# Transposing the second half of the first layer norm by DMA from ScalarE's queue

## The edit

Tiles 8 to 15 are no longer transposed by TensorE and copied by ScalarE. ScalarE issues, right after each of these norms, a transposing DMA from the normalised tile straight into `h1t`. These tiles have five buffers of their own (`hscr` 3 to 7) and a semaphore for each, on which TensorE's projection waits. The norms of tiles 10 to 15 move to other places in ScalarE's order: 10 and 11 at tile 7, then 12 to 15 at tiles 8 to 11, each behind the deviation of the tile after it.

```diff
+BY_DMA = 8
@@
 TR_AT = {0: (0,), 1: (1, 2)}
-TR_AT.update({tt: (tt + 1,) for tt in range(2, TT - 1)})
+TR_AT.update({tt: (tt + 1,) for tt in range(2, BY_DMA - 1)})
+
+NORM1_AT = {7: (10, 11), 8: (12,), 9: (13,), 10: (14,), 11: (15,)}
@@
-    hscr = [... for k in range(3)]
+    hscr = [... for k in range(8)]
@@
+    def h_tile(j):
+        return hscr[j % 3] if j < BY_DMA else hscr[3 + (j - BY_DMA) % 5]
@@
+        s_t1 = [sem(f"s_t1{k}") for k in range(5)]
@@ pe
-                t.wait_ge(s_tev, tt + 1)
+                if tt < BY_DMA:
+                    t.wait_ge(s_tev, tt + 1)
+                else:
+                    t.wait_ge(s_t1[(tt - BY_DMA) % 5], 16 * ((tt - BY_DMA) // 5 + 1))
@@ act
             def first_norm(j):
                 a.wait_ge(s_nb, j + 1)
-                if j >= 3:
+                if 3 <= j < BY_DMA:
                     a.wait_ge(s_tr, j - 2)
-                a.activation(hscr[j % 3][:, :], x_tile(j)[:, :], AF.Identity,
+                if j >= BY_DMA + 5:
+                    a.wait_ge(s_t1[(j - BY_DMA) % 5], 16)
+                a.activation(h_tile(j)[:, :], x_tile(j)[:, :], AF.Identity,
                              scale=rstd[:, j:j + 1], bias=nbias[:, j:j + 1]).then_inc(s_h1, 1)
+                if j >= BY_DMA:
+                    a.wait_ge(s_h1, j + 1)
+                    a.dma_start_transpose(bass.AP(h1t, 128 * j, [[16384, 128], [2048, 8], [1, 128]]),
+                                          h_tile(j)[:, :]).then_inc(s_t1[(j - BY_DMA) % 5], 16)
@@ act
             for tt in range(TT):
                 for j in TR_AT.get(tt, ()):
                     first_row(j)
+                for j in NORM1_AT.get(tt, ()):
+                    if j + 1 < TT:
+                        deviation(j + 1, 1, s_mv, j + 2, s_rs)
+                    first_norm(j)
```

More of the change, by code:

```diff
@@ L191, in _build_nc @@
     xring = [sb(f"xri{i}", [128, 1024], F32, AO + 4096 * i) for i in range(4)]
-    hscr = [sb(f"hs{k}", [128, 1024], BF16, AO + 16384 + 2048 * k) for k in range(3)]
+    hscr = [sb(f"hs{k}", [128, 1024], BF16, AO + 16384 + 2048 * k) for k in range(8)]
     wv = sb("wvsb", [128, 8192], BF16, WO)
```

## What the kernel has to compute

```python
x = x + attn(layernorm(x), Wq, Wk, Wv, Wo, bo)   # 16 heads of 64, rotary, causal
x = x + ffn(layernorm(x), W_r, W_k, W_v, mu_r, mu_k)
# per core x is 2048 x 1024 f32
# attn: q, k, v = h @ Wq, h @ Wk, h @ Wv; softmax(q k^T / 8) v; then @ Wo + bo
# ffn:  r = sigmoid(xr @ W_r^T); relu(xk @ W_k^T)^2 @ W_v^T, times r;
#       xr and xk mix each row with the row before it
```

## The kernel as it stood

| | |
|---|---|
| median of 3 runs | 625.04 us (624.83 to 625.54) |
| the profiled execution | 625.05 us, span of its slowest core 623.5 us |
| spans of the 8 cores | 620.9 to 623.5 us |
| PE (TensorE matmul) busy | 581.7 us, 93% of the span |
| ACT (ScalarE) busy | 406.0 us, 65% |
| DVE (VectorE) busy | 335.0 us, 54% |
| chain that ended last | PE 83%, DMA 5%, DVE 4%, issue 4%, ACT 2% |

### Its profile

How to read it: one execution, slowest core, us unless ns; L and a number is a source line. 1 busy time by engine, 2 the same in 40 slices (tenths; PEclk the granted TensorE clock), 3 DMA queues, 4 the chain that set the end, 5 groups by cost and what they waited for, 6 DMA issues and landing times.

```text
span 623.5 us, 14370 instructions; the slowest of 8 cores (620.9 to 623.5 us)
## 1 busy us (share of the span) xinstructions
PE 581.7 (93%) x4657; PEld 261.4 (42%) x4744; DVE 335.0 (54%) x645; ACT 406.0 (65%) x486; POOL 144.0 (23%) x227
## 2 busy tenths in 40 slices
PE   0699999999999999999899999999999999999996
PEld 0244444444444444444344444444444444444442
DVE  2467355445454534536354455678985944656106
ACT  2697678788778788777887984477047446451360
POOL 4000521211220311212213111262420802605200
PEclk9999999999999999999999999999999999999999
DMA  8964852141331421433524415961894501501103
GB/s 178 223 192 152 119 79 69 29 84 27 64 58 27 71 51 28 76 48 58 93 53 77 81 40 162 175 158 40 125 151 75 175 29 19 184 2 68 68 0 136
DMA packets 61559, 55.25 MB, mean 89 GB/s; under 512 B 39472, under 2 KB 49712, under 8 KB 61488
## 3 DMA queue, kind: packets, MB, share of 16 engines
q1 hardware_dynamic: 51840, 38.57, 23.1%
q0 software_dynamic: 9216, 14.68, 17.6%
q10 hardware_dynamic: 432, 1.08, 0.6%
HBM read 44.08 MB, written 8.39 MB: 84 GB/s over the span
## 4 chain that ended last, share of the span: by engine, by line
PE 83%; DMA 5%; DVE 4%; issue 4%; ACT 2%; SPq 1%; DVEq 0%; POOL 0%; ACTq 0%; POOLq 0%
PE psP L298 15%; PE psO L359 14%; PE psS L352 13%; PE psS L462 7%; PE psS L478 6%; PE psP L322 6%; PE psO L470 4%; PE psS L470 4%; PE psP L306 4%; DMA ax<-x 4%; PE psO L462 2%; PE psO L478 2%; PE psS L306 2%; PE psS L322 2%; ACT er L564 2%
## 5 line engine op out<-in xcount | busy, mean ns | idle before, releaser
L564 ACT ACTIVATE er<-psS 128x1024 bf16<-128x1024 f32 (+1 forms) x288 | 275.3, 977 | 79.9 <-PE psS L352 54.7
L352 PE MATMUL psS<-qt,kt 64*128 64x512 bf16 (+3 forms) x640 | 109.1, 353 | 6.1 <-ACT er L564 2.0
L873 POOL TENSOR_SCALAR_AFFINE_SELECT em<-er 128x256 bf16<-128x256 bf16 x128 | 53.9, 438 | 260.6 <-ACT er L564 236.7
L359 PE MATMUL psO<-vsb,er 128*128 128x65 bf16 x1920 | 107.0, 194 | 2.7 <-DVE aoi L691 2.7
L359 PEld LDWEIGHTS psO<-vsb,er 128*128 128x128 bf16 x1920 | 77.3, 97 | 50.2 <-issue 46.7
L632 DVE CAST qraw<-psP 128x512 bf16<-128x512 f32 x64 | 44.1, 689 | 72.5 <-PE psP L298 72.4
L352 PEld LDWEIGHTS psS<-qt,kt 64*128 64x128 bf16 x640 | 28.8, 93 | 105.4 <-issue 103.3
L298 PE MATMUL psP<-h1t,wq 128*128 128x512 bf16 x235 | 67.7, 379 | 0.6
L298 PE MATMUL psP<-h1t,wk 128*128 128x512 bf16 x232 | 65.7, 380 | 1.0
L900 POOL TENSOR_TENSOR ax<-ax,vtmp 128x512 f32<-128x512 f32 x24 | 40.2, 1706 | 82.2 <-DVE vtmp L828 82.2
L584 ACT ACTIVATE rsb<-psS 128x512 bf16<-128x512 f32 x24 | 14.3, 596 | 59.6 <-PE psS L462 53.0
(11 more groups left out here) (83 smaller groups left out, 661.3 us busy)
## 6 DMA issues: line engine op xcount, KB each, us to landing
ax<-x SPq DMA_DIRECT2D x16, 512.0 KB, 8.0
swp<-qraw SPq DMA_DIRECT2D x256, 32.0 KB, 1.9
out<-ax SPq DMA_DIRECT2D x16, 512.0 KB, 2.8
xri<-x SPq DMA_DIRECT2D x9, 512.0 KB, 5.3
wvsb<-wv POOLq DMA_DIRECT2D x16, 128.0 KB, 7.6
wk<-wk POOLq DMA_DIRECT2D x8, 256.0 KB, 5.4
wq<-wq POOLq DMA_DIRECT2D x8, 256.0 KB, 5.3
wosb<-wo POOLq DMA_DIRECT2D x8, 256.0 KB, 4.8
```

What stands on the lines that cost most here:

```text
L352: ins = t.matmul(psS[n % 2][:, 512 * h + c0:512 * h + c0 + 512 - r0], kt[p % 2][64 * h:64 * h + 64, 128 * J:128 * J + 128], qt[p % 2][64 * ...
L359: return t.matmul(psO[:, 512 * h + 65 * b:512 * h + 65 * b + 65], weights, vsb[:, 1040 * J + 130 * p + 64 * h:1040 * J + 130 * p + 64 * h ...
L564: a.activation(er[n % 4][:, :].rearrange("p (a b) -> p a b", a=2)[:, :, 0:w], psS[n % 2][:, :].rearrange("p (a b) -> p a b", a=2)[:, :, 0: ...
L873: g.affine_select(em[d][:, :].rearrange("p (a b) -> p a b", a=2), er[n % 4][:, :].rearrange("p (a b) -> p a b", a=2)[:, :, c0:c0 + 128], [ ...
```

## On the chip

New time over old: 1.0251, so slower.

The changed kernel takes 641.3 us (641.1 to 642.3) against 625.2 us: ratio 1.0251, 95% interval 1.0222 to 1.0279, slower by some 16 us. The spans of its eight cores are 632.2 to 639.7 us. The granted TensorE clock, 0.998 to 1.000 of full speed per core before, is 0.983 to 0.991 now.

The account below looks back on a forecast made before the run. Until the first score TensorE and ScalarE take turns; ScalarE's order sets the pace and the stage ends at 71.2 us, as now. Late tiles 14 and 15 add 2 us: 627.0 us, range 622.8 to 630.5.

Parts of the forecast that it names:

- The main cause: At the stage's end, GpSimd's second value load makes tiles 14 and 15 land some 2 to 5 us late; +2 taken.
- The base case without the load: Up to the first score, TensorE's 3.6 us of transposes becomes a wait for landings; last projection ends at 71.2 us, as now.
- The prediction's closing steps: At tile 15: norm ends near 66.5 us, transpose lands at 69.4 at best, last projection ends at 71.2.
- the sum: ScalarE from norm 11, about 51.8 us: per tile 0.5 deviation, 1.24 norm, 0.1 wait, 1.25 issue; 0.6 copy every second tile.
- An issue costs ScalarE 1.25 us: ScalarE's eight new issues, at SyncE's 1.25 us each, cost more than the eight copies of 1.01 us saved.
- What the stage lost stayed to the end: Attention behind the stage is TensorE's, so what the stage before the first score gains or loses should stay.
- The way to a gain: ScalarE's issues cost far less than 1.25 us, all land in 2.8 us: 3.6 us go, 621.5 us; faster 0.25.

## Review

### Why the prediction had the direction right and the size wrong

It forecast 627.0 us (622.8 to 630.5), slower with a chance of one half; the kernel took 641.3 us.

**The main cause was named, and sized at a fraction.** The prediction said that GpSimd's second value load, which starts after the norm of tile 14, would make the transposes of tiles 14 and 15 land 2 to 5 us late, and took 2. Tile 14's landed after 6.3 us, which is inside that, and TensorE did not wait for it. Tile 15's landed after 14.5 us instead of the 2.8 us of an undisturbed one: 11.7 us late, and TensorE stood 9.8 us for it. With the load made to wait until tile 15 had landed, the transpose took 4.6 us, 3.9 to 5.0 on the eight cores, and the kernel 630.2 us: that collision alone is some 11 of the 16 us. With the load started two norms earlier, tile 13 took 14.6 us and tile 15 only 3.8.

The mistake lay in the choice between two numbers that the prediction itself quoted: in the second norm of the kernel before, such transposes had landed after 2.8 us in the median and after up to 13.8 us beside a weight load of GpSimd. The case was much the same, transposes of the same size beside such a load (2 MB there, 1.5 MB here by the sizes of the issues), so the slowest row was the estimate. The median comes from stretches without a load. The trace of the kernel before even shows which transposes are slow: of the four beside that load, the two issued before it started landed after 5.8 and 6.6 us, the two issued 5 and 7 us behind its start after 13.8 and 12.6. Tile 15's was issued 3.2 us behind the start. In-order TensorE turns one late tile into a full stop.

**The base case without the load was not zero.** The prediction held that TensorE's eight transposes, 3.6 us, would turn into an equal wait and the stage end where it did. With the load out of the way the kernel is still 5 us slower than before, and the first score 4.6 us later in the mean of the eight cores. The prediction's closing steps can be set beside the slowest core's. It had tile 15's issue at about 66.6 us, right behind its norm, a landing of 2.8 us, and a last projection at full clock (1.89 us).

| | predicted | changed kernel | load behind tile 15 |
|---|---|---|---|
| issue of tile 15's transpose, us | 66.6 | 68.96 | 69.62 |
| landing after, us | 2.8 | 14.5 | 4.6 |
| last projection spans, us | 1.89 | 3.57 | 3.36 |
| the three later or longer by, us | | 2.4 + 11.7 + 1.7 = 15.8 | 3.0 + 1.8 + 1.5 = 6.3 |
| first score later than before, us | | 16.0 | 6.6 |

Behind these differences stand three terms that the sum lacked or had too small:

- ScalarE's copy of tile 7, which TensorE needs next, now stands behind tile 8's issue. TensorE waits 2.5 us for it; before, 0.3 us. The prediction began its sum at norm 11 and never looked at the tile where the old way meets the new one. On the slowest core this wait comes back: TensorE's next group of q starts at 50.8 instead of 49.2 us, VectorE, which copies that group first, starts the statistics of tile 13 at 54.6 instead of 53.0 us, and ScalarE waits 2.5 us for them before norm 12. With the load behind tile 15, putting that copy first brought tile 15's issue 1.2 us forward in the mean of the eight cores.
- The landings of tiles 9, 10 and 11 were counted at 2.8 us. They took 5.8, 6.2 and 6.9 us, and TensorE waited 0.4, 2.2 and 1.3 us for them. The loads of x and SyncE's swaps move at the same time (from 50 to 60 us the queue of SyncE has 61% of the engines' time and the transposes 37%); that these are the reason is inferred, as no run moved them. With the load moved, TensorE still waits for tile 15 on six of the eight cores, and that wait covers these; on the other two it runs its last three tiles through.
- The clock. At full clock eight matmuls span 1.89 us. After TensorE's waits the granted clock is near 0.5, which is the level of 1.2 GHz, and the same eight span 3.57 us at 61.0 and at 83.7 us, 1.7 us more each.

ScalarE's wait of 2.5 us, for VectorE's mean and variance of tile 13 (`mv`):

```profile
56.29 0.29 ACT L530 ACTIVATE lnv<-mv,epsb 128x1 f32<-128x1 f32 x1 [2.52 <-DVE mv L642]
```

The clock, in four-microsecond stretches of the changed kernel (length, busy time of PE, PEld, DVE, ACT and POOL with their instruction counts, granted clock, DMA share, GB/s):

```profile
54.00:58.00 4.00, 1.83 (x9) 0.71 (x8) 3.69 (x11) 1.62 (x3) 0.00 (x0) 1.00 0.91 199
58.00:62.00 4.00, 2.73 (x9) 0.82 (x7) 3.03 (x9) 2.18 (x5) 0.00 (x0) 0.53 1.01 235
...
74.00:78.00 4.00, 0.00 (x0) 0.00 (x0) 0.40 (x1) 0.53 (x1) 0.00 (x0) 1.00 1.38 172
78.00:82.00 4.00, 0.00 (x0) 0.00 (x0) 0.00 (x0) 0.00 (x0) 0.00 (x0) 0.59 0.86 160
82.00:86.00 4.00, 2.34 (x6) 0.89 (x7) 0.00 (x0) 0.00 (x0) 0.00 (x0) 0.50 0.02 4
```

TensorE is busy 1.8 of 4 us from 54 us on, and the clock of the next stretch is 0.53. It does nothing from 74 to 82 us, and the clock is 0.50 when tile 15 at last arrives.

**What held.** An issue costs ScalarE 1.25 us (median 1,251 ns), as read from SyncE's; ScalarE, in order, saves a copy of 1.01 us and pays that, so taking its copies away freed nothing. What the stage lost stayed to the end: the first score is 16.0 us later and the span 16.2 us longer. The way to a gain, cheap issues and undisturbed landings, failed on both halves.

**How the packets meet stays open.** From 69 to 83.5 us ScalarE's queue moves 1,088 packets and GpSimd's 1,418, and the latter take 124 ns of an engine each against 17.6 ns for a transposing packet that has the engines to itself. The Trainium skill, "DMA: Bandwidth & Descriptors", section "Queues, rings and completion order", says that each DMA engine takes the queues that have work in turn, a packet at a time. Turns of one to one would fit the two totals, but not their course: from 69 to 73 us, right after tile 15's issue, the load moves 576 packets and tile 15's transpose none, and in the kernel with the load started earlier the load moves 544 from 62 to 66 us and tile 13's transpose, just issued, none. Only after that do the two move side by side. Whether the transposing packets were already queued in those four microseconds, and whether a packet of the profile is a packet of that page, the trace doesn't show.

### What to carry to other kernels

Before a transpose goes from TensorE to a DMA, list what else the DMA engines move in that stretch, and take the landing from rows where the same kind of load runs beside it, not from the median. A transfer that an in-order engine waits for belongs ahead of a bulk load, or the load behind it: starting the load nine microseconds later gave back some 11 us here. And price the idle time of TensorE twice, once as the wait and once as the slow clock behind it.

### What was not expected of the hardware

- A transposing DMA of 128x1024 bf16 landed after 2.8 us when alone and after 9 to 15 us when issued some 3 to 6 us behind the start of GpSimd's weight load, whichever tile it was; for tiles 15 and 13 hardly a packet moved in the first four microseconds after the issue. Those issued half a microsecond ahead of the load took 4.0 (tile 12, load early) and 6.3 us (tile 14).
- Beside that load the issue can hold the issuing engine as well: 7.4 us on ScalarE for tile 14 with the load started early, against a median of 1.25 us in the changed kernel.
